# One pass of 16 matmuls, split by rows, for two weighted sums of the output weight in a gated-attention and FFN layer

**Profile.** The page is one execution under the profiler, slowest core; times in us unless marked ns, Lnnn a source line. Parts: engine busy times, 40 slices in busy tenths (PEclk is TensorE's granted clock), DMA queues, the critical chain, the costliest instruction groups (busy, mean ns, idle before and its releaser), DMA issues.

```text
span 914.7 us, 16199 instructions; the slowest of 8 cores (907.0 to 914.7 us)
## 1 busy us (share of the span) xinstructions
PE 872.5 (95%) x6094; PEld 411.8 (45%) x6094; DVE 330.7 (36%) x567; ACT 249.8 (27%) x475; POOL 131.5 (14%) x138
## 2 busy tenths in 40 slices
PE   6599999999999996899999999999999999999998
PEld 2264444444454543344444444444444444444443
DVE  3524674854685373365522121121221211111111
ACT  1561258237535810344331111111111110000000
POOL 4020210311111151113031111111100000000000
PEclk9799999999999997999999999999999999999999
DMA  9996534544645299654379565577552002332222
GB/s 185 208 169 101 132 77 112 137 116 117 150 117 129 72 136 180 133 100 111 70 106 135 62 69 51 64 80 77 62 46 24 1 1 92 115 102 105 92 93 92
DMA packets 135516, 92.00 MB, mean 101 GB/s; under 512 B 115088, under 2 KB 115344, under 8 KB 135440
## 3 DMA queue, kind: packets, MB, share of 16 engines
q0 software_dynamic: 59264, 31.70, 28.5%
q1 hardware_dynamic: 76176, 59.26, 25.7%
HBM read 85.40 MB, written 19.40 MB: 115 GB/s over the span
## 4 chain that ended last, share of the span: by engine, by line
PE 84%; DMA 6%; DVE 4%; issue 3%; ACT 2%; SPq 1%; POOL 0%; DVEq 0%; ACTq 0%; POOLq 0%
PE p_r L576 35%; PE p_r L588 18%; PE p_r L471 9%; PE p_r L559 6%; PE p_r L458 5%; PE p_r L383 4%; DMA s_xr<-xs 2%; DMA s_yT<-s_y 2%; DVE s_st L600 1%; DMA x2d<-s_xr 1%; PE p_s L527 1%; DVE s_wo L688 1%; PE p_b L510 1%; PE p_b L543 1%; PE p_b L471 1%
## 5 line engine op out<-in xcount | busy, mean ns | idle before, releaser
L576 PE MATMUL p_r<-s_x2T,s_wgu 128*128 128x512 bf16 x1536 | 333.2, 379 | 0.7 <-ACT s_act L868 0.5
L576 PEld LDWEIGHTS p_r<-s_x2T,s_wgu 128*128 128x128 bf16 x1536 | 149.6, 98 | 180.7 <-issue 1.2
L588 PE MATMUL p_r<-s_wd,s_hff 128*128 128x512 bf16 x768 | 165.9, 379 | 1.1 <-DVE s_hff L753 1.1
L753 DVE SCALAR_TENSOR_TENSOR s_hff<-p_r,s_act 128x512 bf16<-128x512 f32 x96 | 66.3, 692 | 246.4 <-PE p_r L576 240.6
L868 ACT ACTIVATE s_act<-p_r 128x512 f32<-128x512 f32 x96 | 57.2, 597 | 246.1 <-PE p_r L576 246.1
L588 PEld LDWEIGHTS p_r<-s_wd,s_hff 128*128 128x128 bf16 x768 | 75.1, 98 | 92.0 <-issue 1.6
L761 DVE TENSOR_TENSOR s_x<-p_r,s_x 128x512 f32<-128x512 f32 x32 | 22.1, 692 | 144.9 <-PE p_r L588 144.9
L559 PE MATMUL p_r<-s_wo,s_yT 128*128 128x512 bf16 x256 | 62.2, 399 | 10.9 <-DMA s_yT<-s_y 10.9
L1034 POOL TENSOR_TENSOR s_xr<-s_xr,s_bw 128x1024 f32<-128x1024 f32 x16 | 34.0, 2125 | 245.7 <-DMA s_xr<-xs 230.0
L458 PE MATMUL p_r<-s_wv,s_xT 128*128 128x512 bf16 x288 | 64.2, 379 | 0.0
L471 PE MATMUL p_r<-s_xT,s_wq 128*128 128x512 bf16 x256 | 57.3, 379 | 0.0
(11 more groups left out here) (106 smaller groups left out, 662.5 us busy)
## 6 DMA issues: line engine op xcount, KB each, us to landing
s_xr<-xs SPq DMA_DIRECT2D x16, 512.0 KB, 4.1
x2d<-s_xr SPq DMA_DIRECT2D x16, 512.0 KB, 4.3
s_x<-x2d SPq DMA_DIRECT2D x16, 512.0 KB, 3.8
out<-s_x SPq DMA_DIRECT2D x15, 512.0 KB, 2.8
s_x<-xs SPq DMA_DIRECT2D x14, 512.0 KB, 4.9
s_wgu<-wgi POOLq DMA_DIRECT2D x24, 256.0 KB, 5.7
s_wgu<-wui POOLq DMA_DIRECT2D x24, 256.0 KB, 8.4
s_wd<-wdi POOLq DMA_DIRECT2D x8, 768.0 KB, 12.1
```

Of the source, the lines that this page charges most:

```text
L576: mm = t.matmul(p_ring[b][:], s_wgu[wgu_of(hc)[0]][:, at_w + TILE * j:at_w + TILE * (j + 1)], s_x2T[:, 4096 * t4 + 512 * j:4096 * t4 + 512 ...
L588: mm = t.matmul(p_ring[b][:], s_hff[hc][:, TILE * ts:TILE * (ts + 1)], s_wd[:, D * hc + 512 * hf:D * hc + 512 * (hf + 1)], start=(hc == 0) ...
L753: v.scalar_tensor_tensor(s_hff[hc][:, 512 * t4:512 * (t4 + 1)], p_ring[bank[(*st, 0)]][:], SCL * SCL, s_act[i % 2][:], ALU.mult, ALU.mult) ...
```

**Timings so far.**

| | before |
|---|---|
| median of 3 runs | 934.49 us |
| lowest, highest | 917.47, 934.76 us |
| profiled execution | 916.27 us |
| its span, slowest core | 914.7 us (the others from 907.0) |
| PE busy | 872.5 us, 95% |
| DVE, ACT, POOL busy | 330.7, 249.8, 131.5 us |
| PE's share of the chain that ended last | 84% |
| DMA's, DVE's share of that chain | 6%, 4% |

**Task.**

```python
def attn(x):                                   # x: [1, 16384, 1024] f32
    q, k, v = heads(x @ Wq), heads(x @ Wk), heads(x @ Wv)      # 16 heads of 64
    a = sigmoid(heads(x @ Wg))
    for t in range(T):                         # a scan; h is [16, 64, 64]
        h = a[t][..., None] * h + k[t][..., None] * v[t][..., None, :]
        y[t] = einsum("hd,hde->he", q[t], h)
    return (layernorm(y) * gamma + beta) @ Wo

def ffn(x):                                    # int32 weights, scaled by 1/127, hidden size 3072
    return (silu(x @ w_gate.T) * (x @ w_up.T)) @ w_down.T

x = x + attn(layernorm(x))
x = x + ffn(layernorm(x))
```

**Change tried.** Gamma and beta are put into one left matrix, gamma in columns 0 to 63 and beta in columns 64 to 127 of each block of 128, so one pass of 16 matmuls leaves gamma's sums in rows 0 to 63 and beta's in rows 64 to 127. DVE copies each half of the rows out, gamma's as f32 into a new tile `s_gm`, and two transfers issued by SP copy each to the other half of the rows. `wm` waits for gamma's transfer and reads `s_gm` instead of PSUM, and GpSimd's first addition of beta's row waits for the other transfer. In the order, two more projection tiles come ahead of the first `wm` (the two that came behind parts 3 and 7 no longer do). `s_gm` lies in the bytes of `s_y` and `s_yT`, so ScalarE's first write of `s_y` waits for the end of the rescaling.

```diff
+    out += take(rest, 2)
     for j in range(8):
-        out += take(rest, 1) + [("wm", j)] + take(rest, j % 4 == 3)
+        out += take(rest, 1) + [("wm", j)]
...
     s_gb = at("s_gb", D, BF16, 170)
-    s_bb = at("s_bb", D, BF16, 172)
+    s_gm = at("s_gm", D, F32, 174)
...
-            if st[0] == "wo" and i >= 2:
-                bank[(*st, i)] = 2 + i
-            else:
-                bank[(*st, i)] = n_ring % n_banks
-                n_ring += 1
+            bank[(*st, i)] = n_ring % n_banks
+            n_ring += 1
...   # TensorE
-                t.wait_ge(g_gb, 2)
-                for i in range(4):
-                    hf = i % 2
-                    lhs = s_bb if i < 2 else s_gb
-                    b = ring((*st, i))
+                t.wait_ge(g_gb, 1)
+                for hf in range(2):
+                    b = ring((*st, hf))
                     for j in range(8):
-                        mm = t.matmul(p_ring[b][:], lhs[:, TILE * j:TILE * (j + 1)],
+                        mm = t.matmul(p_ring[b][:], s_gb[:, TILE * j:TILE * (j + 1)],
                                       s_wo[:, D * j + 512 * hf:D * j + 512 * (hf + 1)],
                                       start=(j == 0), stop=(j == 7))
                     mm.then_inc(pe_wo, 1)
-                    busy[b] = (v_bw, i + 1) if i < 2 else (v_wo, 14 + i - 1)
+                    busy[b] = (v_bw, hf + 1)
...   # VectorE
-                    v.tensor_copy(s_bw[:, 512 * hf:512 * (hf + 1)],
-                                  p_ring[bank[(*st, hf)]][:]).then_inc(v_bw, 1)
+                    part = slice(512 * hf, 512 * (hf + 1))
+                    v.tensor_copy(s_gm[0:64, part], p_ring[bank[(*st, hf)]][0:64, :]).then_inc(v_gm, 1)
+                    own.saw(v_gm)
+                    v.tensor_copy(s_bw[64:128, part], p_ring[bank[(*st, hf)]][64:128, :]).then_inc(v_bw, 1)
...
             elif kind == "wm":
                 j = st[1]
+                v.wait_ge(gm_in, 16)
                 for hf in range(2):
-                    v.wait_ge(pe_wo, 3 + hf)
                     part = s_wo[:, D * j + 512 * hf:D * j + 512 * (hf + 1)]
-                    v.scalar_tensor_tensor(part, part, s_gam[:, j:j + 1], p_ring[bank[("wo", 2 + hf)]][:],
+                    v.scalar_tensor_tensor(part, part, s_gam[:, j:j + 1],
+                                           s_gm[:, 512 * hf:512 * (hf + 1)],
                                            ALU.mult, ALU.subtract).then_inc(v_wo, 1)
...   # ScalarE, step B
                 if r:
                     s.wait_ge(yt_in, 16 * r)
+                else:
+                    s.wait_ge(v_wo, 16)
...   # SyncE
+            elif kind == "wo":
+                sy.wait_ge(v_gm, 2)
+                sy.dma_start(out=s_gm[64:128, :], in_=s_gm[0:64, :]).then_inc(gm_in, 16)
+                sy.wait_ge(v_bw, 2)
+                sy.dma_start(out=s_bw[0:64, :], in_=s_bw[64:128, :]).then_inc(bw_in, 16)
...   # GpSimd
-        for buf, col, sc in ((s_gb, s_gam, 1.0 / D), (s_bb, s_bet, 1.0)):
-            for j in range(8):
-                ins = g_.tensor_scalar(buf[:, TILE * j:TILE * (j + 1)], c_ones, col[:, j:j + 1], sc,
+        for j in range(8):
+            for i, (col, sc) in enumerate(((s_gam, 1.0 / D), (s_bet, 1.0))):
+                at_b = TILE * j + 64 * i
+                ins = g_.tensor_scalar(s_gb[:, at_b:at_b + 64], c_ones[:, 0:64], col[:, j:j + 1], sc,
                                        ALU.mult, ALU.mult)
...
                 if r == 0:
-                    g_.wait_ge(v_bw, 2)
+                    g_.wait_ge(bw_in, 16)
```

More of the change, by code:

```diff
@@ L276, in build_program @@
     xt_in = [S(f"xt_in{i}") for i in range(8)]
+    gm_in, bw_in = S("gm_in"), S("bw_in")
     yt_in = S("yt_in")
@@ L299, in build_program @@
     v_xn, v_t, v_km = S("v_xn"), S("v_t"), S("v_km")
-    v_yv = S("v_yv")
+    v_yv, v_gm = S("v_yv"), S("v_gm")
     v_ys, v_o, v_s2, v_hff, v_res = S("v_ys"), S("v_o"), S("v_s2"), S("v_hff"), S("v_res")
@@ L305, in build_program @@
     steps = order()
-    RING = {"T": 1, "KT": 1, "G": 1, "L": 1, "V": 1, "K": 1, "Q": 1, "F": 1, "D": 1, "C": 2, "wo": 4}
+    RING = {"T": 1, "KT": 1, "G": 1, "L": 1, "V": 1, "K": 1, "Q": 1, "F": 1, "D": 1, "C": 2, "wo": 2}
     p_ring = p_ring + p_b + p_s
@@ L1012, in gpsimd_program @@
         g_.wait_ge(v_xn, NS - 1)
-        for buf, col, sc in ((s_gb, s_gam, 1.0 / D), (s_bb, s_bet, 1.0)):
-            for j in range(8):
-                ins = g_.tensor_scalar(buf[:, TILE * j:TILE * (j + 1)], c_ones, col[:, j:j + 1], sc,
+        for j in range(8):
+            for i, (col, sc) in enumerate(((s_gam, 1.0 / D), (s_bet, 1.0))):
+                at_b = TILE * j + 64 * i
+                ins = g_.tensor_scalar(s_gb[:, at_b:at_b + 64], c_ones[:, 0:64], col[:, j:j + 1], sc,
                                        ALU.mult, ALU.mult)
-            ins.then_inc(g_gb, 1)
-            own.saw(g_gb)
+        ins.then_inc(g_gb, 1)
+        own.saw(g_gb)
         for st in steps:
```

**After the run.** Change in run time: +0.31%.

Over 15 runs each, the changed kernel's median is 936.27 us (lowest 918.43) beside 933.37 us (lowest 914.27) for the kernel before. The ratio is 1.0031, with a 95% interval of 1.0017 to 1.0045: about 2.8 us slower, within 2%, and against the forecast. Both medians hold executions in which one die's clock was lower; the ratio leaves them out.

What follows compares the result with a forecast made beforehand. TensorE was taken to bound the kernel, with VectorE taking over at 124.5 us where the change acts. Of a 3 to 4 us earlier attention output, about 3 us reaches the end: 917.5 - 3 = 914.5 us, range 910 to 933 us.

Steps and rivals of the forecast that it cites:

- TensorE saves a pass of 3.45 us and frees two banks: Second means pass removed: TensorE reaches the window's first small matmuls near 121 instead of 124.5 us; its 1.06 us wait goes.
- VectorE's 16 rescaling operations go on at 742 ns, and it ends 0.5 to 1.5 us earlier: Output weight's rescaling on VectorE: begins near 110 us as before, two evictions fewer in between, ends 0.5 to 1.5 us earlier.
- The transfer of gamma's sums lands at 108 to 111 us, 3 to 6 us behind its issue: Added 256 KB transfer ahead of the rescaling: issued near 105 us, landing at 108 to 111 us during three query evictions.
- TensorE then waits about 2 us for the mask and the state: Before the attention output: TensorE fills its lead with two gate tiles, then waits about 2 us; output starts near 129 us.
- It ends slower, near 921 us, if the transfer lands near 118 us and VectorE ends 7 us later: Slower case: transfer queued behind an input load lands near 118 us, rescaling ends 7 us later, total about 921 us.
- What is gained or lost there reaches the end: After the attention output's start, mostly TensorE's own chain: about 3 us of the 3 to 4 us gain reaches the end.
- The time lies between 910 and 933 us, and within 2% with a chance of 0.96: Total time: 914.5 us predicted, range from the spread of three earlier times; over 2% faster 0.02, slower 0.02.

**Why the prediction was wrong.**

The main cause of the measured loss is a collision between VectorE and GpSimd: the change moved the second operand of the rescaling of the output weight from PSUM into SBUF, and GpSimd's operations that run beside it now stop it. It costs 4.2 us of VectorE in a stretch that VectorE bounds. This was shown in a form of the kernels in which all transposing transfers are plain copies of the same bytes (the transposition is left out; waits and order stay). There, with a single wait added that moves GpSimd's two additions of beta's row (and the copy that follows them) behind the first attention output, the changed kernel's ratio to the kernel before went from 0.9972 to 0.9930, and its first attention output started 4.6 us earlier.

- **TensorE saves a pass of 3.45 us and frees two banks: right.** With both the collision and the transfer taken away, the first output started 4.1 us earlier than in the kernel before, in the mean of the eight cores, and the total fell by 0.44% or 4.0 us (0.9913 against 0.9957). That is more than the 3 us forecast: beside the four cores where the kernel before ran its next 16 gate matmuls in about 3.6 us the gain is 3.2 to 3.4 us, about the pass alone, and beside the four where they took about 5.3 us it is 4.9 to 5.1 us.
- **VectorE's 16 rescaling operations go on at 742 ns, and it ends 0.5 to 1.5 us earlier: wrong, the step that failed.** They ended 6.2 us later (132.31 against 126.11 us). The start was 3.1 us later; two operations took 2.28 and 2.61 us under GpSimd's additions, which with a shorter collision further on makes 4.2 us; two evictions fewer in between gave back about 1.2 us. The prediction took a duration measured with a PSUM operand for an operation with an SBUF operand, and did not look at what GpSimd does in the same microseconds. The kernel before had the same overlap, at 111.46 us, and paid nothing for it.
- The Trainium skill, "SBUF — State Buffer", section "Who interferes with whom", states: "A DVE instruction with two SBUF inputs contends with a GpSimd instruction that reads SBUF", and that one with at most one SBUF input, outside its two-port modes, does not. The traces agree on both sides: 2.73 us for four operations without GpSimd and 6.14 us beside it with the operand in SBUF; 1.39 us for two beside the same additions with the operand in PSUM.
- **The transfer of gamma's sums lands at 108 to 111 us, 3 to 6 us behind its issue: too early on the slowest core.** It was issued at 105.66 us, as foreseen, but landed 7.5 us later, at 113.16 us; the eight cores show 5.0 to 7.5 us, five of them 6.0 us or less. An input load of 512 KB was issued 0.6 us before it and three transfers right behind it; how much of the landing time is theirs was not tested. Leaving out the transfer alone moved the first output by 1.6 us in the mean of the eight cores and the ratio by 0.16%, within its intervals.
- **TensorE then waits about 2 us for the mask and the state: wrong place.** VectorE's lateness delayed the moments (mean and variance) for the layer norm of a later window, so ScalarE, waiting for them, held back its evictions of value tiles, and TensorE stood 6.28 us ahead of the last of them. The granted clock was 0.50 behind that wait (1.2 GHz), and eight matmuls took 3.57 us. TensorE then came to the output about when VectorE's state was ready: on the slowest core it did not wait again, on the seven others 0.3 to 1.1 us. The hole is a consequence and not the cause: with the norms put behind all tiles it went away, TensorE waited 9.69 us for VectorE's state instead, and the kernel became 0.3% slower (1.0003 against 0.9972). With collision and transfer both taken away the wait was where it was forecast, 1.59 us long.
- **It ends slower, near 921 us, if the transfer lands near 118 us and VectorE ends 7 us later: near in size, by luck.** VectorE did end 6.2 us later and the kernel was 2.8 us slower, but of these 6.2 us the landing at 113.16 us explains only 3.1.
- **What is gained or lost there reaches the end: right.** The first output moved by 1.9 us and what follows it did not change (778.7 and 778.6 us), in the means of the eight cores.
- **The time lies between 910 and 933 us, and within 2% with a chance of 0.96: the first wrong, the second right for little.** The range rested on three executions and was too narrow for the kernel before too, whose median came to 933.37 us; the changed kernel's is 936.27 us. That the time stayed within 2% says nothing for the mechanism, since a gain of 3 us and a loss of 3 us both lie within it.

The terms close, in the means of the eight cores from means pass to first output: 4.1 us won, 4.6 us lost to the collision and 1.6 us to the transfer make a loss of 2.1 us, and 2.0 us were measured with plain copies and 1.9 us in the kernels as they were. The total time does not resolve that loss with plain copies (0.9972 against 0.9957, intervals overlapping). The collision there was identical (6.14 us for the four operations), so the reading carries over; that the changed kernel with its transposing transfers would gain as much from later additions was not measured.

**What to carry to other kernels.**

When a change moves an operand from PSUM to SBUF, price the operation again from a row with the same operand places, and look at what GpSimd runs in the same stretch: an unchanged shape and a median of 746 ns, 4 ns more than before, hid two operations of 2.3 and 2.6 us. Where the engines meet, delay the one that has slack; here a single wait on GpSimd brought the first output of the changed kernel, in its form with plain copies, from 2.0 us later than in the kernel before to 2.6 us earlier, and the ratio from 0.15% above that kernel's to 0.27% below it, where the two intervals just touch. And an engine that bounds a stretch passes its delay on through in-order neighbours, so TensorE's longest wait in a stretch (here 6.28 us, behind ScalarE) need not be what has to be removed.

**What the runs showed of the hardware that was not expected.**

- VectorE's operations were not all slowed a little: two additions of 2.12 and 2.39 us held one rescaling operation each, 2.28 and 2.61 us against 0.74 us, and each of these ended about 0.55 us behind its addition. GpSimd's pair stretched from 4.40 to 4.66 us. A pair of short copies on GpSimd collided as well: it took 2.56 us instead of 2.20, and six rescaling operations 4.85 us instead of 4.06.
- A transfer of 256 KB inside SBUF, issued 0.6 us behind a load of 512 KB on the same queue, took 5.0 to 7.5 us to land on the eight cores.
- TensorE's granted clock fell to 0.50 behind waits of 6.28 and 9.69 us. In the kernel before it fell to a mean of 0.67 on the slowest core behind waits of 1.06 and 0.22 us between small matmuls, and 16 gate matmuls took 5.31 us. But three of the eight cores had the same two waits (1.05 and 0.22 us) and a granted clock of 1.00, with 3.4 to 3.6 us for these matmuls; what decides between the two stays open. A stretch of the changed kernel and one of the kernel before, each on its slowest core (the third column from the end is the granted clock):

```profile
126.20:129.60 3.40, 3.40 (x8) 0.96 (x8) 3.19 (x7) 0.77 (x2) 2.42 (x2) 0.50 0.49 106
127.40:132.60 5.20, 5.20 (x21) 1.83 (x20) 2.77 (x5) 1.23 (x2) 0.00 (x0) 0.67 0.80 150
```
